# A two-layer convolution and state-space kernel on one core: the scan step is reordered on four engines, and TensorE multiplies zeros while it waits in the head

## The chip, the cores and the metric

The kernel runs on one core of a Trainium2 chip. The metric is the device time of one execution, in microseconds (us), lower is better. A profile shows one execution; its span runs from the first to the last instruction, and its own time is the span and what lies around it.

## The reference, cut to what matters

Input `x` is 16 x 64 x 32 x 32 in float32. Two residual layers follow each other, each behind a group normalisation over pairs of channels (32 groups of 64 channels):

```python
x = x + dct2d(groupnorm(x))                      # 32x32 DCT along both axes
x = x + ssm(groupnorm(x), weights)

# ssm, per image, u: 1024 tokens x 64 channels
z0, x0, z, xBC, dt = split(u @ in_proj_w.T)
dt  = softplus(dt + dt_bias)
xBC = silu(causal_conv4(xBC))                    # -> xs (4 heads x 16), B (32), C (32)
h_t = h_{t-1} * exp(dt_t * A) + dt_t * x_t * B_t # scan over the 1024 tokens
y   = (h_t . C_t + D * x_t) * silu(z)
y   = y * rsqrt(mean(y*y) + eps) * norm_w
out = concat([silu(z0) * x0, y]) @ out_proj_w.T
s   = sigmoid(relu(mean(out) @ se_w1.T + b1) @ se_w2.T + b2)
out = out * s                                    # a gate per channel
```

## The kernel before, in words

The 16 images are worked in eight pairs n = 0 to 7 (`PAIRS`), two images of 64 channels making 128 partitions. The 1024 tokens are cut in 8 chunks of 128 (index i or v), each of two sub-chunks of 64; the scan over sub-chunks is one VectorE scan (`state`, L564), and inside a chunk the decays are a matrix product (`diff`: logarithms by TensorE into a PSUM bank, exponential by ScalarE, product with C.B by VectorE or, for chunks 3 and 7, by GpSimd, `main` on each engine). A half s is 512 tokens.

It is a software pipeline with the order written out by hand, one instruction stream to each engine, and semaphores between them. `step(n)` on each engine does the scan of pair n, the front (norms, DCT, projections) of pair m = n + 1, and the end (root mean square, output product, gate) of pair n - 1. Nothing reorders at run time: an instruction that waits holds back all that stands behind it on its engine.

The names that the change touches:

- `norm1`, `norm2`: the group statistics of the first and second layer, 128 x 2 products on TensorE (L899, L900); on ScalarE `norm1` and `norm2` (L734, writes `u`) apply them. In between are VectorE `norm_var` (L405, L407), GpSimd `norm` (L334) and VectorE `norm_shift` (L412).
- `dct1`, `dct2` (L914, L920): 512-column float32 products into `fa`; `dct_out` (L468) transposes the result out of `fa`.
- `project_dt`, `project_z0`, `project_x0`, `project_z`, `project_xbc` (L928 to L959) read `u`; the last reads `uu`, four shifted copies of `u` that SyncE's queue copies (`shift`, L259 to L262). `sums` (L967) are the decay sums.
- `decay_to` (L1043) fills `bsm`, `decay_exp` (L788) takes the exponential; `state_y` (L1029) is the part of y from earlier sub-chunks, in 32 x 32 tiles; `main` (L1079) the part from the same chunk; `main_late` the second sub-chunks.
- `diff_banks` names the four PSUM banks that the `diff` of chunks 0 to 3 (and 4 to 7) go round.
- `out_product` (L1123), `out_sum` (L819), `out_mean` (L613), `out_gates1` (L1129), `out_relu` (L618), `out_gates2` (L1133), `out_exp` (L824) and `out_gated` (L628) end pair n - 1.

The head, before the loop, runs pair 0 alone: `dct1(0)`, `norm1(0)`, `dct2(0)`, `norm2(0)`, then the projections. A float32 product of TensorE stands in the trace as two matmul passes.

Of the kernel before, what the change touches and what calls it, by code (L numbers as in the profile page):

```python
# [21 lines left out]
BATCH, CH, SIDE = 16, 64, 32  # L22
# [65 lines left out]
def build(nc, x, const, weight, lrows, rrows, hrows, out):  # L88
# [3 lines left out]
    with ExitStack() as ctx:  # L92
# [71 lines left out]
        bb = ps("bb", [P, 2, HALF])  # L164
        diff_banks = bb[:, 0, :], bb[:, 1, :], bsm[:, :], fa[:, 1, :]
        entering = bsm[:, 0:STATE * LINKS].rearrange("p (a k) -> p a k", k=LINKS)
        dt_ps = fsm[:, 128:128 + CHUNKS * SIDE]
        se1_ps, se2_ps = fsm[0:32, 16:17], fsm[:, 17:18]
        sums_ps = bsm[:, 0:GCOLS]
# [152 lines left out]
        @block.gpsimd  # L322
        def _(pool):
            nc.gpsimd.memset(rms_eps[:, :], RMS_EPS)
            nc.gpsimd.memset(mhalf[:, :], -0.5).then_inc(res_free[0], 16)
            nc.gpsimd.memset(st_dec[:, :, :], 0.0).then_inc(res_free[1], 16)
            nc.gpsimd.memset(e_ch[:, 0:SUB], 0.0)
# [64 lines left out]
        def _(dve):  # L392
# [243 lines left out]
            def step(n, p, k):  # L636
# [11 lines left out]
                if later(n):  # L648
                    y_norm(n - 1, 0)
                state(n)  # L650
                if later(n):
                    y_norm(n - 1, 1)
                dct_out(m)
                main(n, range(0, 2))
                if later(n):
                    out_mean(n - 1)
                state_y(n, 0)
                main(n, range(2, 3))
                if later(n):
# [59 lines left out]
        def _(act):  # L719
# [95 lines left out]

            def out_sum(n):
                for s in range(2):
                    act.wait_ge(o_done, 2 * n + s + 1)
                    nc.scalar.activation(out_of(n)[:, s * HALF:(s + 1) * HALF], out_bank(n, s), ACT.Identity,  # L819
                                         accum_out=osum[:, s:s + 1]).then_inc(o_ready, 1)  # L820

# [52 lines left out]
            y_rms(PAIRS - 2, 0)  # L874
            y_rms(PAIRS - 2, 1)
            cb(PAIRS - 1)
            direct(PAIRS - 1, 1)
            decay_exp(PAIRS - 1, 0)
            main(PAIRS - 1, range(0, 2))
            decay_exp(PAIRS - 1, 1)  # L880
            main(PAIRS - 1, range(2, 5))
            out_sum(PAIRS - 2)
            main(PAIRS - 1, range(5, 8))
            y_square(PAIRS - 1, 0)
# [3 lines left out]
            out_exp(PAIRS - 2)  # L888
            out_sum(PAIRS - 1)
            out_exp(PAIRS - 1)  # L890

        @block.tensor
        def _(pe):
            pe.wait_ge(const_loaded, 16)
            mm = nc.tensor.matmul

            def norm(m, g):
# [7 lines left out]
            def norm2(m):  # L905
                if later(m):
                    pe.wait_ge(se_exp, m - 1)
                norm(m, 1)
# [22 lines left out]
            def project_z0(m, s):  # L931
                if s == 0:
                    pe.wait_ge(dct_ready, m + 1)
                elif later(m):
                    pe.wait_ge(g_ready, products(m - 1, 4))
                mm((fa, bb)[s][:, 0, :], W["z0"], u[:, s * HALF:(s + 1) * HALF], start=True, stop=True).then_inc(z0_done, 1)

            def project_x0(m, s):
                if s == 0:
                    pe.wait_ge(l_ready, CHUNKS * m)  # L940
                elif later(m):
                    pe.wait_ge(g_ready, products(m - 1, 5))
                mm((fa, bb)[s][:, 1, :], W["x0"], u[:, s * HALF:(s + 1) * HALF], start=True, stop=True).then_inc(x0_done, 1)  # L943
# [18 lines left out]
            def sums(m):  # L962


                pe.wait_ge(gate_ready, m + 1)
                pe.wait_ge(e_ready, 2 * m)
                mm(bsm[:, 0:GCOLS], C["suf"], g_a[:, :], start=True, stop=True)  # L967
# [45 lines left out]

            def state_y(n):

                pe.wait_ge(st_ready, n + 1)
                if n == PAIRS - 1:
                    pe.wait_ge(yn_ready, 4 * n)
                for s in range(2):
                    if later(n) and n < PAIRS - 1:  # L1020
                        pe.wait_ge(o_ready, 2 * n - 1 + s)
                    for j in range(1 - s, CHUNKS):
                        q = s * CHUNKS + j
                        for b in range(2):
                            for half in range(2):
                                at = (1 - b) * CH + half * STATE
                                r = slice(at, at + STATE)
                                y_at = b * CH + half * STATE
                                last = mm(ba[y_at:y_at + STATE, s, j * SUB:(j + 1) * SUB], st_t[r, q - 1, :],  # L1029
                                          (ct if at == BROW[b] else xbc)[b][r, q * SUB:(q + 1) * SUB], start=True, stop=True)  # L1030
                    last.then_inc(yi_done, 1)

            def decay_to(n, s):

                if s == 0:
                    pe.wait_ge(drows_loaded, DROWS_SENT * n + DROWS_SENT)
                    pe.wait_ge(st_ready, n + 1)
# [10 lines left out]
            def diff(n, v):  # L1048

                if v == 0:  # L1050
                    pe.wait_ge(cbs0_ready, n + 1)
                if v == 1:
                    pe.wait_ge(cbs_ready, n + 1)
                if v == 2:
                    pe.wait_ge(e_ready, 2 * n + 2)
                if v == 3 and n + 1 < PAIRS:
                    pe.wait_ge(dct_ready, n + 2)
                if v >= 4:
# [76 lines left out]
            def step(n, p):  # L1135
# [50 lines left out]
            pe.wait_ge(setup_done, 8)  # L1186
# [20 lines left out]
            cb(PAIRS - 1, 1)  # L1207
            state(PAIRS - 1, 1)
            out_product(PAIRS - 2, 0, 0)
            decay_to(PAIRS - 1, 0)  # L1210
            diff(PAIRS - 1, 0)
            diff(PAIRS - 1, 1)
            decay_to(PAIRS - 1, 1)
            state_y(PAIRS - 1)
            diff(PAIRS - 1, 2)
            diff(PAIRS - 1, 3)
            main(PAIRS - 1, range(0, 4))
            out_product(PAIRS - 2, 0, 1)
# [116 lines left out]
```

## Time and profile before

| what | value |
|---|---|
| median of 3 runs | 397.27 us (397.01 to 402.16) |
| the profiled execution's own time | 396.02 us |
| its span | 394.2 us |
| mean granted TensorE clock | 0.894 of 2.4 GHz |
| TensorE matmul busy | 342.0 us, 87% |
| VectorE, ScalarE, GpSimd busy | 65%, 50%, 24% |

A busy share is a mean over the span: it tells which engine is near its limit, not which wait ends last in a stage. The views used are the page's busy shares and slices, a table by stage (from the start of one state scan to the next), the waits of TensorE, and the instructions in order of time.

### The profile page before, as it was taken

How to read it: one execution, taken by the hardware profiler on the slowest of the kernel's cores; microseconds unless marked ns; L12 is line 12 of the kernel's file. 1: busy time of each engine (PE TensorE's matmuls, PEld its weight loads, DVE VectorE, ACT ScalarE, POOL GpSimd, SP SyncE). 2: the span in 40 equal slices, each digit the busy share in tenths (PEclk: the TensorE clock that was granted, in tenths of full speed). 3: DMA queues.
4: the chain of work that ended last, by engine and by line, in shares of the span. 5: the costliest groups of instructions: out<-in, count | busy, mean ns of one | idle time of the engine just before them, and what ended most of it. 6: DMA issues, size and time to landing. Idle time of an engine off the chain costs nothing. (4 is left out here: it accounts for less than half of the span.)

```text
span 394.2 us, 11448 instructions
## 1 busy us (share of the span) xinstructions
PE 342.0 (87%) x5008; PEld 193.9 (49%) x5008; DVE 254.7 (65%) x506; ACT 198.9 (50%) x329; POOL 93.9 (24%) x99
## 2 busy tenths in 40 slices
PE   3469987999799998999999988999799988987773
PEld 1134654565544754465644754465544754545430
DVE  3744676658557786668457786668647785637534
ACT  1033554475536655474536655474636654483531
POOL 2400244003420234003420234003520234002500
PEclk9759996999879998999779998999879996999855
DMA  8852215110260225111260225111330225020202
GB/s 280 187 133 72 58 37 117 46 34 5 58 161 14 78 57 121 43 35 57 58 162 13 79 57 117 46 33 59 77 90 13 78 55 111 2 59 33 58 0 106
DMA packets 21265, 28.58 MB, mean 72 GB/s; under 512 B 15328, under 2 KB 15328, under 8 KB 21216
## 3 DMA queue, kind: packets, MB, share of 16 engines
q1 hardware_dynamic: 21216, 27.86, 26.9%
q8 instruction: 39, 0.64, 0.7%
q14 instruction: 10, 0.08, 0.1%
HBM read 8.19 MB, written 4.19 MB: 31 GB/s over the span
## 5 line engine op out<-in xcount | busy, mean ns | idle before, releaser
L1079 PE MATMUL ba<-gmat,xdt 64*32 64x64 f32 x2048 | 46.9, 237 | 13.7 <-DVE gmat L587 11.0
L1079 PEld LDWEIGHTS ba<-gmat,xdt 64*32 64x32 f32 x2048 | 34.5, 116 | 40.5 <-issue 24.8
L334 POOL TENSOR_TENSOR gs<-gs,mhalf 128x1 f32<-128x1 f32 x16 | 8.8, 548 | 133.6 <-DVE gs L407 133.6
L348 POOL TENSOR_TENSOR xdt<-xbt,g_dt 128x256 f32<-128x256 f32 x32 | 22.1, 716 | 74.9 <-DVE xd L556 74.9
L958 PE MATMUL fa<-uu,conv_w 128*128 128x512 f32 x64 | 34.1, 614 | 0.0
L959 PE MATMUL fa<-uu,conv_w 128*128 128x512 f32 x64 | 32.6, 591 | 0.0
L587 DVE TENSOR_TENSOR gmat<-bb,cbs 128x512 f32<-128x512 f32 x32 | 21.3, 686 | 17.1 <-ACT bb L795 16.9
L769 ACT ACTIVATE xbc<-fa,wgt 128x512 f32<-128x512 f32 x32 | 21.7, 679 | 13.2 <-PE fa L959 13.2
L362 POOL TENSOR_TENSOR gmat<-gmat,cbs 128x512 f32<-128x512 f32 x16 | 20.3, 1267 | 32.1 <-ACT gmat L795 32.1
L339 POOL TENSOR_TENSOR x<-x_in,x 128x1024 f32<-128x1024 f32 x7 | 16.5, 2360 | 39.3 <-DVE x L468 39.3
L764 ACT ACTIVATE zs<-fa 128x512 f32<-128x512 f32 x16 | 9.6, 597 | 29.0 <-PE fa L948 29.0
L607 DVE TENSOR_TENSOR ystack<-yg,ba 64x512 f32<-64x512 f32 x32 | 21.4, 669 | 3.2 <-ACT ba L814 2.7
L734 ACT ACTIVATE u<-x,gs 128x1024 f32<-128x1024 f32 x8 | 9.9, 1241 | 26.3 <-DVE gs L412 26.3
L914 PE MATMUL fa<-wt,cst 128*128 128x512 f32 x32 | 17.6, 677 | 6.3 <-DVE wt L438 6.3
L534 DVE TENSOR_TENSOR mlp<-z0s,fa 128x512 f32<-128x512 f32 x8 | 5.5, 688 | 24.2 <-PE fa L943 24.2
L788 ACT ACTIVATE e_ch<-bsm 128x448 f32<-128x448 f32 (+1 forms) x16 | 9.1, 567 | 23.9 <-PE bsm L1043 23.9
L1010 PE MATMUL bsm<-xbt,xd 64*64 64x32 f32 x480 | 17.0, 220 | 4.6 <-DVE xd L556 4.6
L357 POOL TENSOR_TENSOR td<-td,e_ch 128x512 f32<-128x512 f32 x16 | 20.7, 1296 | 0.0
L1010 PEld LDWEIGHTS bsm<-xbt,xd 64*64 64x64 f32 x480 | 15.2, 134 | 11.1 <-DVE xd L556 10.6
L959 PEld LDWEIGHTS fa<-uu,conv_w 128*128 128x128 f32 x64 | 12.1, 189 | 15.4 <-issue 15.4
L1112 PE MATMUL ba<-ysq,cst 128*128 128x512 f32 x32 | 17.4, 664 | 2.6 <-ACT ysq L806 2.6
L920 PE MATMUL fa<-ht,cst 128*128 128x512 f32 x32 | 17.1, 659 | 2.6 <-DVE ht L460 2.6
(144 smaller groups left out, 751.9 us busy)
## 6 DMA issues: line engine op xcount, KB each, us to landing
uu<-u SPq DMA_DIRECT2D x32, 256.0 KB, 4.0
x_in<-in_x SPq DMA_DIRECT2D x8, 512.0 KB, 5.4
ystack<-mlp SPq DMA_DIRECT2D x16, 256.0 KB, 3.9
out<-res SPq DMA_DIRECT2D x8, 512.0 KB, 3.1
rrow<-in_rrows SPq DMA_DIRECT2D x4, 512.0 KB, 8.9
ct<-xbc SPq DMA_DIRECT2D x16, 128.0 KB, 2.3
wgt<-in_weight SPq DMA_DIRECT2D x1, 803.5 KB, 6.3
cst<-in_const SPq DMA_DIRECT2D x1, 520.0 KB, 4.5
```

The lines of the kernel that those rows point to most:

```text
L348: nc.gpsimd.tensor_tensor(xdt[:, b, :, :, at:at + HDIM], turned_x(b)[:, :, odd::2, :], per_head(g_dt[:, :], b)[:, :, odd::2, :], ALU.mult)\
L357: nc.gpsimd.tensor_tensor(td[:, cols], td[:, cols], e_ch[:, cols], ALU.add).then_inc(td_ready, 1)
L362: nc.gpsimd.tensor_tensor(gmat[v][:, :, :, :], gmat[v][:, :, :, :], cbs[:, :, v, :].unsqueeze(2).to_broadcast([P, 2, HEADS, SUB]), ALU.mult)\
L587: nc.vector.tensor_tensor(gmat[v][:, :, :, :], diff_banks[v % 4].rearrange("p (b h i) -> p b h i", b=2, h=HEADS), cbs[:, :, v, :].unsqueez ...
L607: nc.vector.tensor_tensor(ystack[b][r, cols], yg[r, cols], ba[r, s, :], ALU.mult)\
L769: nc.scalar.activation(xbc[b][:, s * HALF:(s + 1) * HALF], fa[:, s, :], ACT.Silu, bias=W[f"convb{b}"]).then_inc(xbc_ready, 1)
L914: last = mm(fa[:, s, :], C["dct"], wt[:, s * HALF:(s + 1) * HALF], start=True, stop=True)
L958: mm(fa[:, s, :], conv_w[:, b, 0, :], uu[:, b, s * HALF + 2:s * HALF + 2 + HALF], start=True, stop=False)
L959: mm(fa[:, s, :], conv_w[:, b, 1, :], uu[:, b, s * HALF:s * HALF + HALF], start=False, stop=True)\
L1010: last = mm(entering[(1 - b) * CH:(2 - b) * CH, :, 2 * k + t], xd2[r, b, k, :], xbt[b][r, k, at:at + STATE], start=True, stop=True)
L1079: last = mm(ba[r:r + 2 * HDIM, s, j * SUB:(j + 1) * SUB], xdt[steps, b, i, pair, odd * 2 * HDIM:(odd + 1) * 2 * HDIM], gmat[i][steps, b, 2 ...
L1112: mm(ba[:, s, :], C["batch"], ysq[:, s * HALF:(s + 1) * HALF], start=True, stop=True).then_inc(yss_done, 1)
```

## The change

The head. `st_dec` is cleared first on GpSimd, and TensorE multiplies this 128 x 480 tile of zeros by itself into `ba`, whose content is not used there: three times before `dct1(0)` (ahead of the wait for the constants), once after `norm1(0)`, five times after `dct2(0)`, twice after `norm2(0)`.

The step, on TensorE: `diff` 0 and 1 go ahead of `dct2`; the two halves of `out_product` are split, the first between `decay_to` 0 and 1, the second behind the first half of `state_y`, which is split too; `main` 0 and 1 run ahead of the second half of `state_y`; `norm2(m)` moves from behind `main` 2 to ahead of it; the gate products come later; the `x0` product of half 0 goes ahead of the last `main_late`. Bank 2 and 3 of `diff` are exchanged, the gate products go into `fa` rather than `fsm`; the wait for the gate's exponential moves from `norm2` to `project_z0`.

The step, on VectorE: `dct_out` goes ahead of the second `y_norm`, `out_mean` behind the first `state_y`, `norm2_stats` ahead of `main` 2, `out_relu` behind `norm_var`. On ScalarE: `direct(n, 1)` goes to the front, `main` 0 and 1 ahead of the first `decay_exp`, the halves of `out_sum` are split, `norm2` runs behind `main` 5 and `out_exp` behind `norm2`. The last pair is changed in the same manner.

```diff
-        diff_banks = bb[:, 0, :], bb[:, 1, :], bsm[:, :], fa[:, 1, :]
+        diff_banks = bb[:, 0, :], bb[:, 1, :], fa[:, 1, :], bsm[:, :]
-        se1_ps, se2_ps = fsm[0:32, 16:17], fsm[:, 17:18]
+        se1_ps, se2_ps = fa[0:32, 0, 0:1], fa[:, 0, 1:2]
...
 # VectorE step
                 state(n)
+                dct_out(m)
                 if later(n):
                     y_norm(n - 1, 1)
-                dct_out(m)
                 main(n, range(0, 2))
+                state_y(n, 0)
                 if later(n):
                     out_mean(n - 1)
-                state_y(n, 0)
+                norm2_stats(m)
                 main(n, range(2, 3))
+                state_y(n, 1)
+                norm_var(m, 1)
                 if later(n):
                     out_relu(n - 1)
-                norm2_stats(m)
-                state_y(n, 1)
-                norm_var(m, 1)
                 main(n, range(4, 5))
...
 # ScalarE step
+                direct(n, 1)
                 cb(n)
+                main(n, range(0, 2))
                 decay_exp(n, 0)
-                main(n, range(0, 2))
                 if later(n):
-                    out_sum(n - 1)
+                    out_sum(n - 1, 0)
                 decay_exp(n, 1)
-                main(n, range(2, 4))
+                main(n, range(2, 3))
+                if later(n):
+                    out_sum(n - 1, 1)
+                main(n, range(3, 6))
+                norm2(m)
                 if later(n):
                     out_exp(n - 1)
-                direct(n, 1)
-                main(n, range(4, 5))
-                norm2(m)
-                main(n, range(5, 8))
+                main(n, range(6, 8))
...
 # TensorE
+            def keep_busy(times):
+                zeros = st_dec[:, :, :].rearrange("p a k -> p (a k)")
+                for _ in range(times):
+                    mm(ba[:, 0, 0:STATE * LINKS], zeros[:, 0:P], zeros, start=True, stop=True)
...
                 state(n, 1)
+                diff(n, 0)
+                diff(n, 1)
                 dct2(m)
                 decay_to(n, 0)
-                diff(n, 0)
-                diff(n, 1)
                 if later(n):
                     out_product(n - 1, 1 - p, 0)
+                decay_to(n, 1)
+                diff(n, 2)
+                state_y(n, 0)
+                if later(n):
                     out_product(n - 1, 1 - p, 1)
-                decay_to(n, 1)
-                state_y(n)
-                diff(n, 2)
                 diff(n, 3)
+                main(n, range(0, 2))
+                state_y(n, 1)
+                norm2(m)
                 if later(n):
                     out_gates1(n - 1)
-                main(n, range(0, 1))
+                main(n, range(2, 4))
                 if later(n):
                     out_gates2(n - 1)
-                main(n, range(1, 3))
-                norm2(m)
-                main(n, range(3, 4))
                 main_late(n, 0)
...
                 main(n, range(6, 8))
                 project_x0(m, 1)
+                project_x0(m, 0)
                 main_late(n, 1)
-                project_x0(m, 0)
...
+            pe.wait_ge(res_free[1], 16)
+            keep_busy(3)
+            pe.wait_ge(const_loaded, 16)
             dct1(0)
             norm1(0)
+            keep_busy(1)
             dct2(0)
+            keep_busy(5)
             norm2(0)
+            keep_busy(2)
             pe.wait_ge(weight_loaded, 16)
```

## Rows read from the trace of the kernel before

**Rows 1.** The page: busy shares, and the granted clock in 40 slices, in tenths.

```profile
PE 342.0 (87%) x5008; PEld 193.9 (49%) x5008; DVE 254.7 (65%) x506; ACT 198.9 (50%) x329; POOL 93.9 (24%) x99
PEclk9759996999879998999779998999879996999855
```

**Rows 2.** Stages 0 to 6: length; PE, PEld, DVE, ACT, POOL busy; granted clock; DMA.

```profile
50.72:93.15 42.43, 38.99 (x615) 22.73 (x616) 28.02 (x55) 23.23 (x36) 11.21 (x11) 0.92 0.19 48
93.15:137.69 44.54, 41.40 (x627) 24.00 (x628) 31.10 (x62) 24.76 (x41) 11.19 (x11) 0.92 0.26 69
137.69:181.33 43.64, 40.65 (x627) 23.32 (x628) 31.77 (x63) 24.75 (x41) 11.22 (x11) 0.96 0.27 71
181.33:226.56 45.23, 43.00 (x627) 25.14 (x628) 31.08 (x62) 24.76 (x41) 11.20 (x11) 0.89 0.26 68
226.56:270.26 43.70, 40.48 (x627) 23.22 (x628) 31.76 (x62) 24.76 (x41) 11.22 (x11) 0.96 0.27 70
270.26:314.67 44.41, 41.22 (x627) 23.51 (x628) 31.14 (x62) 24.75 (x41) 11.22 (x11) 0.92 0.22 57
314.67:359.04 44.37, 39.52 (x620) 22.53 (x622) 26.12 (x55) 23.88 (x41) 10.66 (x10) 0.92 0.23 58
```

**Rows 3.** Waits of TensorE: us in total, times, longest us.

```profile
PE ba L1079 <- DVE gmat L587: 11.0, 9, 1.8
...
PE bsm L1043 <- DVE st_t L568: 5.0, 8, 1.4
...
PE fsm L1133 <- DVE se L618: 1.7, 4, 0.5
```

**Rows 4.** Instructions in order of time, 0 to 75 us: start, length, engine.

```profile
0.80 0.50 POOL L326 MEMSET st_dec<- 128x480 f32 x1
...
6.31 3.75 PE L914 MATMUL fa<-wt,cst 128*128 128x512 f32 x4 [6.31 <-DVE wt L438]
...
13.19 3.19 PE L920 MATMUL fa<-ht,cst 128*128 128x512 f32 x4 [2.56 <-DVE ht L460]
...
16.49 1.25 DVE L468 STREAM_TRANSPOSE x<-fa 128x1024 f32<-128x1024 f32 x1 [1.06 <-PE fa L920]
...
20.88 0.59 PE L899 MATMUL fsm<-mv,cst 128*128 128x2 f32 x2 [4.50 <-DVE mv L399]
...
24.65 1.08 PE L928 MATMUL fsm<-u,wgt 128*32 128x256 f32 x8 [2.77 <-ACT u L734]
...
25.67 2.07 PE L936 MATMUL fa<-u,wgt 128*128 128x512 f32 x2
...
33.74 0.33 PE L967 MATMUL bsm<-g_a,cst 128*128 128x64 f32 x2
...
34.37 1.12 PE L958 MATMUL fa<-uu,conv_w 128*128 128x512 f32 x2
...
45.15 1.98 PE L914 MATMUL fa<-wt,cst 128*128 128x512 f32 x4
```

**Rows 5.** TensorE's instructions in order of time, step 4.

```profile
183.65 0.38 PE L1043 MATMUL bsm<-lrow,head_rows 128*64 128x448 bf16 x2 [0.51 <-DVE st_t L568]
183.83 0.63 PE L1067 MATMUL bb<-rrow,lrow 128*64 128x256 bf16 x8
...
197.65 0.65 PE L1079 MATMUL ba<-gmat,xdt 64*32 64x64 f32 x16 [0.59 <-DVE gmat L587]
```

**Rows 6.** ScalarE's instructions in order of time, step 4.

```profile
180.34 0.60 ACT L781 ACTIVATE cbs<-bb 128x512 f32<-128x512 f32 x1 [1.73 <-PE bb L995]
...
185.49 0.60 ACT L819 ACTIVATE o<-ba 128x512 f32<-128x512 f32 x1
...
195.15 1.24 ACT L734 ACTIVATE u<-x,gs 128x1024 f32<-128x1024 f32 x1 [2.29 <-DVE gs L412]
196.30 0.57 ACT L795 ACTIVATE bb<-bb 128x512 f32<-128x512 f32 x1
```

**Rows 7.** The page: DMA issues of `uu`, KB each, us to landing.

```profile
uu<-u SPq DMA_DIRECT2D x32, 256.0 KB, 4.0
```

More of the change, by code:

```diff
@@ L323, in _ @@
         def _(pool):
+            nc.gpsimd.memset(st_dec[:, :, :], 0.0).then_inc(res_free[1], 16)
             nc.gpsimd.memset(rms_eps[:, :], RMS_EPS)
             nc.gpsimd.memset(mhalf[:, :], -0.5).then_inc(res_free[0], 16)
-            nc.gpsimd.memset(st_dec[:, :, :], 0.0).then_inc(res_free[1], 16)
             nc.gpsimd.memset(e_ch[:, 0:SUB], 0.0)
@@ L814, in y_rms, with out_sum @@
                 nc.scalar.activation(ba[:, s, :], ba[:, s, :], ACT.Exp, scale=-0.5).then_inc(yr_ready, 1)
[L816 to L820, printed above, removed]
+            def out_sum(n, s):
+                act.wait_ge(o_done, 2 * n + s + 1)
+                nc.scalar.activation(out_of(n)[:, s * HALF:(s + 1) * HALF], out_bank(n, s), ACT.Identity,
+                                     accum_out=osum[:, s:s + 1]).then_inc(o_ready, 1)
             def out_exp(n):
@@ L875, in _ @@
             y_rms(PAIRS - 2, 1)
+            direct(PAIRS - 1, 1)
             cb(PAIRS - 1)
-            direct(PAIRS - 1, 1)
+            main(PAIRS - 1, range(0, 2))
             decay_exp(PAIRS - 1, 0)
-            main(PAIRS - 1, range(0, 2))
             decay_exp(PAIRS - 1, 1)
-            main(PAIRS - 1, range(2, 5))
-            out_sum(PAIRS - 2)
-            main(PAIRS - 1, range(5, 8))
+            out_sum(PAIRS - 2, 0)
+            main(PAIRS - 1, range(2, 6))
+            out_sum(PAIRS - 2, 1)
+            main(PAIRS - 1, range(6, 8))
             y_square(PAIRS - 1, 0)
@@ L888, in _ @@
             out_exp(PAIRS - 2)
-            out_sum(PAIRS - 1)
+            out_sum(PAIRS - 1, 0)
+            out_sum(PAIRS - 1, 1)
             out_exp(PAIRS - 1)
@@ L893, in _ @@
         def _(pe):
-            pe.wait_ge(const_loaded, 16)
             mm = nc.tensor.matmul
+            def keep_busy(times):
+                zeros = st_dec[:, :, :].rearrange("p a k -> p (a k)")
+                for _ in range(times):
+                    mm(ba[:, 0, 0:STATE * LINKS], zeros[:, 0:P], zeros, start=True, stop=True)
             def norm(m, g):
@@ L905, in norm2 @@
             def norm2(m):
-                if later(m):
-                    pe.wait_ge(se_exp, m - 1)
                 norm(m, 1)
@@ L933, in project_z0 @@
                     pe.wait_ge(dct_ready, m + 1)
+                    if later(m):
+                        pe.wait_ge(se_exp, m - 1)
                 elif later(m):
@@ L938, in project_x0 @@
             def project_x0(m, s):
[L939 to L942, printed above, removed]
+                if later(m):
+                    pe.wait_ge(g_ready, products(m - 1, 6 - s))
                 mm((fa, bb)[s][:, 1, :], W["x0"], u[:, s * HALF:(s + 1) * HALF], start=True, stop=True).then_inc(x0_done, 1)
@@ L965, in sums @@
                 pe.wait_ge(gate_ready, m + 1)
-                pe.wait_ge(e_ready, 2 * m)
+                pe.wait_ge(l_ready, CHUNKS * m)
                 mm(bsm[:, 0:GCOLS], C["suf"], g_a[:, :], start=True, stop=True)
@@ L1012, in state, with state_y @@
                 last.then_inc(s_done, 1)
-            def state_y(n):
-                pe.wait_ge(st_ready, n + 1)
+            def state_y(n, s):
+                if s == 0:
+                    pe.wait_ge(st_ready, n + 1)
                 if n == PAIRS - 1:
                     pe.wait_ge(yn_ready, 4 * n)
[L1019 to L1031, printed above, removed]
+                elif later(n):
+                    pe.wait_ge(o_ready, 2 * n - 1 + s)
+                for j in range(1 - s, CHUNKS):
+                    q = s * CHUNKS + j
+                    for b in range(2):
+                        for half in range(2):
+                            at = (1 - b) * CH + half * STATE
+                            r = slice(at, at + STATE)
+                            y_at = b * CH + half * STATE
+                            last = mm(ba[y_at:y_at + STATE, s, j * SUB:(j + 1) * SUB], st_t[r, q - 1, :],
+                                      (ct if at == BROW[b] else xbc)[b][r, q * SUB:(q + 1) * SUB], start=True, stop=True)
+                last.then_inc(yi_done, 1)
             def decay_to(n, s):
                 if s == 0:
-                    pe.wait_ge(drows_loaded, DROWS_SENT * n + DROWS_SENT)
                     pe.wait_ge(st_ready, n + 1)
@@ L1051, in diff @@
                     pe.wait_ge(cbs0_ready, n + 1)
+                    pe.wait_ge(drows_loaded, DROWS_SENT * n + DROWS_SENT)
                 if v == 1:
                     pe.wait_ge(cbs_ready, n + 1)
-                if v == 2:
+                if v == 2 and n + 1 < PAIRS:
+                    pe.wait_ge(dct_ready, n + 2)
+                if v == 3:
                     pe.wait_ge(e_ready, 2 * n + 2)
-                if v == 3 and n + 1 < PAIRS:
-                    pe.wait_ge(dct_ready, n + 2)
                 if v >= 4:
@@ L1208, in _ @@
             state(PAIRS - 1, 1)
+            diff(PAIRS - 1, 0)
+            diff(PAIRS - 1, 1)
             out_product(PAIRS - 2, 0, 0)
             decay_to(PAIRS - 1, 0)
-            diff(PAIRS - 1, 0)
-            diff(PAIRS - 1, 1)
             decay_to(PAIRS - 1, 1)
-            state_y(PAIRS - 1)
+            state_y(PAIRS - 1, 0)
             diff(PAIRS - 1, 2)
             diff(PAIRS - 1, 3)
+            state_y(PAIRS - 1, 1)
             main(PAIRS - 1, range(0, 4))
```

## The prediction

> **What bounds the kernel now.** I read the busy shares first, then the table by stage, then TensorE's waits, then the instructions in order of time in the head and in one step. The busy shares put TensorE first, 87% against 65% of VectorE [rows 1]: the reader is to see that a gain has to come out of TensorE's time, by filling its waits or by raising its clock. The table by stage gives steps of 42.43 to 45.23 us, of which TensorE is busy all but 2.2 to 4.9 [rows 2]. The waits that repeat are three: 1.4 us or less for the transposed state, eight times, 5.0 in total; up to 1.8 before the same-chunk products, 11.0 in total; up to 0.5 before the second gate product [rows 3]. The order of time shows each in its place. The first stands behind `dct2`, with two `diff` right after it [rows 5]. The second has a cause on ScalarE: `u` (1.24 us) sits ahead of the exponential of chunk 5 [rows 6], `u` itself waits 2.29 for the statistics, and TensorE's next product waits for what VectorE makes of that exponential [rows 5].
>
> The clock is the other half. It has two levels, and the table by stage gives each step's mean: 0.96 in steps of 43.64 and 43.70 us, 0.92 in 44.37 to 44.54 (without step 0, which has no older pair to finish), 0.89 in 45.23 [rows 2]. Twice (1 - clock) of the length is the time at 1.2 GHz: 45 us over the seven steps. From 0.96 to 0.92 this time grows by 3.6 us and the step by 0.75: one us at the low level costs about 0.21 us, so that all of it is worth some 9.5 us.
>
> The head is slow as well. The first DCT takes 3.75 us, the same product in step 0 takes 1.98 [rows 4], although the slices show a high grant at the very start [rows 1]. The products take the full length of the low level long before the record shows it; I believe the durations. The Trainium skill (TensorE: Matmul & The Clock Gate, Part 1: The HAM clock gate) says that the throttled state is the default and that activity releases it, which the 3.75 us bears out and the record of the first slice does not.
>
> **The change, part by part: the head.** The zero tile is cleared in 0.50 us [rows 4], now first, so TensorE can begin at about 1.3 us. A 512-column pass costs 3.75 / 4 = 0.94 at the low level and 1.98 / 4 = 0.50 at the high one [rows 4]; 480 columns are 0.88 and 0.46, a product of two passes 1.76 and 0.93. Three of them end at 6.6 at worst against a DCT that starts at 6.31: 0.3 late if nothing speeds up on the way, nothing if it does. One product (0.93) lies in the 2.56 us wait for `dct2`, five (4.6) in the 4.50 us wait for `norm2`, two (1.9) in the 2.77 us wait for `u` [rows 4]. These waits are their cover; at the low level five cost 8.8 and two 3.5, and 4.3 + 0.75 of that sticks out. A clear of 0.50 us that comes earlier delays GpSimd's two small constants by as much, and they are not read before the first norm, some 10 us on.
>
> With the clock up, `dct1` gives 3.75 - 1.98 = 1.8, `dct2` 3.19 - 1.98 = 1.2, the small products of `norm2` some 0.4. VectorE's weight set-up, which ends 1.06 us ahead of the transposition at 16.49 [rows 4], moves with its predecessor by 1.8, so that the transposition comes 1.8 + 1.06 = 2.9 to 3.0 earlier. From `project_dt` (24.65) to `sums` (33.74) are 9.1 us; four 512-column products there at 2.07 each [rows 4] become 0.99, but the chain of the gates, ScalarE's table and `z0` behind `project_dt` does not shrink, so I count 3.0 and not 4.3. That is 6.4. It meets the copies of `u`: 4.0 us to land [rows 7], issued one after another, so some 6.9 from `u` to the last; `project_xbc` starts 9.8 after `u` now (34.37 less 24.6), so the slack is 2.9 and the stretch cannot shrink by more. The initial loads share the queue then. I take 5.5. Ends: 6.4, and a loss of 0.3 + 4.3 + 0.75 = 5.4 if the clock does not rise.
>
> The skill speaks against this part: the same page and section puts the cost of the ramp at under 1% of a typical span, an estimate of 3.9 us here. The sum below would be 1.6 us less of a gain by it. The 1.8 + 1.2 + 3.0 from the rows says more; I keep the rows.
>
> **The steps, seven of them.** *State wait.* Two `diff` (0.63 us with their tail, about 0.44 of issue) move ahead of `dct2`, into the 0.51 us wait [rows 5]. They need the rows of the decays, for which the first `decay_to` shows no wait 2 us later [rows 5], and the `cbs` copy that ScalarE finishes at 180.94 [rows 6], just in time. Gain 0.4.
>
> *Chunk 5.* `u` now follows the exponential of chunk 5, and `norm2` goes ahead of `main` 2. The wait of up to 1.8 us (0.6 in step 4, where the low clock fills the time) has its cause removed [rows 3, 5, 6]. What is late next is chunk 6, whose exponential stands behind `u`; but TensorE has `project_dt` and two `z0` products ahead of it, over 2 us. Gain 1.2 to 1.8.
>
> *Gate product.* `out_gates2` comes after `main` 3, some 1.5 us behind its sum: gain 0.3 (up to 0.5 in [rows 3]).
>
> *Waits added.* `state_y` of half 0 needs `out_sum` of half 0, which takes 0.60 and its accumulator 0.21 [rows 6] behind an output product that itself comes right after the first `decay_to` (183.65 [rows 5]): by my count TensorE arrives some 0.4 us early. Behind it stand the second output product, `diff` 3 and `main`. `main` 0 needs VectorE's first `state_y`, behind two `gmat`: 0.2. `norm2` needs statistics that on VectorE are behind `out_mean`, which needs both halves of `out_sum`: by my count 0.1 of slack. Bounds together: 0.4 to 1.5 us.
>
> *Moves at no cost.* `direct` (half the partitions, ahead of `cb` on ScalarE) lies in the 1.73 us wait there [rows 6]; without that cover it costs its 1.15. `dct_out` ahead of `y_norm` swaps two VectorE operations of like length; the later `y_norm` is read by the second output product, which is later still. SyncE's queue has no new issue; its copies of `mlp` wait for the second output product, 1.5 us later than now, and are issued well ahead of `u`. The copies of `u` start earlier by as much as `u`; 6.9 us from `u` to landing stays inside the roughly 8 us of TensorE work between them.
>
> The terms are 0.4 + 1.6 + 0.3 less 0.6, 1.7, and writing one step out in full, each instruction at the earliest time its engine and its waits allow, at the high clock for old and new, gives 2.9 (it also closes gaps that the idle column hides in the drain of the product before). I take 2.4, between the two. Ends 1.0 (waits added at 1.5) and 2.9. Seven steps: 16.8 (7 to 20).
>
> **The clock in the steps.** The stretch of small tiles and waits from `state_y` to `project_dt`, in which the clock falls in all seven steps, gets some 2 us shorter and has an output product in its midst. I assume that two fifths of the 45 us go: at 0.21 that is 3.8, less what a tighter step feels more: 3.0. Ends: 10 (all gone) and -3.
>
> **The last pair** gains about 0.5: chunk 5's exponential no longer stands behind an `out_sum`. Ends -1 and 1.5.
>
> Sum: 5.5 + 16.8 + 3.0 + 0.5 = 25.8 off the 396.02 of the profiled execution, 370.2. The median of the runs is 1.25 above that execution; so 371.5.
>
> **The rivals.** *Another wait takes the place.* If `norm2` or `state_y` stalls for 1.5 us, the step gains 1.0: 396.02 - 5.5 - 7 - 0.5 + 1.25 = 384. For: four waits with less than half a us of slack in one chain. Against: VectorE is 65% busy [rows 1].
>
> *The zeros do not lift the clock, or it falls back between them.* The head loses up to 5.4 instead of gaining 5.5: 371.5 to 382.5 by degree, 379 likely. For: after the first DCT the clock in the slices does not stay up [rows 1]. Against: from 31 us on it does, once TensorE is filled without a gap.
>
> *The clock stays up in the steps.* With 2.9 a step, 10 for the clock and 6.4 in the head: 396.02 - 38 + 1.25 = 359.
>
> *The reordering does not do what it says* (the steps keep their length because TensorE's instructions, not its waits, set it): only the head is left, 391. Against: 2.2 to 4.9 us of every step without a product [rows 2].
>
> *Slower.* The fall of the clock moves, and the low stretch comes to lie on the wide products. From `project_dt` to `sums` six of them take 2.07 instead of 0.99 each [rows 4], 6.5 us a step; less the 2.4 gained and the 1.4 that the low stretch costs now, 2.7 a step, 19 in seven, less 6 for head and end: 396.02 + 13 + 1.25 = 410. It decides once the wide products bear more than about 4.7 us of extra time a step (2.4 + 1.4 + 6 / 7). For: step 4, at 0.89, is the longest [rows 2]. Against: these wide products are what stands before each rise.
>
> **How the numbers follow.** Forecast 0.60; another wait 0.13; head not lifted 0.11; clock stays up 0.07; reordering idle 0.06; slower 0.03. Two per cent, about what a measurement of this kernel tells from no change, is 7.9 us: 389.3 to 405.2. The first four are faster, less some of the second's tail: 0.88; same 0.09; slower 0.03. The forecast's own range is 364 to 379; with bounds and rivals 360 to 388, which leaves out the last two and half of the fast one.
>
> **What would show it.** `dct1` at 2 us and no low clock between 10 and 31 us; `sums(0)` near 28; steps of 40 to 42 us; no wait over 0.5 before `main` 5; `state_y` waiting for `out_sum`. Wrong if steps stay near 44, with a new line among TensorE's waits, or if the clock's mean in the steps falls.

## The result, and the profile after

The changed kernel takes 372.94 us (median of 4 runs, 372.25 to 375.35) against 397.14 for the kernel before beside it: a ratio of 0.9374, 95% interval 0.9288 to 0.9459. It is faster. The forecast was 371.5, with a range of 360 to 388. In what follows each ratio is to runs of the kernel before on the same chip; its interval leaves disturbed runs out, so it need not be the quotient of the medians. A profile shows one execution: those of e2, e3, e12 and e13 are the longest of their runs.

The profiled execution took 372.25 us, 23.8 less than the 396.02 of the one before. Cut at the eight state scans of VectorE, the difference lies so:

| stretch | before, us | after, us | less | forecast |
|---|---|---|---|---|
| start to scan 0 (head) | 50.72 | 46.42 | 4.30 | 5.5 |
| scan 0 to scan 7 (seven steps) | 308.32 | 289.30 | 19.02 | 16.8 + 3.0 |
| scan 7 to the end (last pair) | 35.16 | 34.75 | 0.41 | 0.5 |
| span | 394.2 | 370.5 | 23.7 | 25.8 |

The page of the changed kernel answers to [rows 1] and [rows 7]: busy shares, clock slices, and landing time of the copies of `u`.

```profile
PE 341.4 (92%) x5030; PEld 195.0 (53%) x5030; DVE 255.3 (69%) x506; ACT 200.5 (54%) x329; POOL 94.0 (25%) x99
PEclk9899999999999996999899998999789999996856
uu<-u SPq DMA_DIRECT2D x32, 256.0 KB, 4.7
```

TensorE's busy time looks unchanged (342.0, now 341.4), but 11.45 us of the new sum are zeros: its own work takes 12.0 us less. In the seven steps 7.3 of the 19.0 us are shorter busy time and 11.7 are time without a product. The table by stage, in the columns of [rows 2]:

```profile
46.42:84.80 38.38, 36.65 (x618) 21.85 (x616) 29.19 (x55) 23.53 (x36) 11.21 (x11) 1.00 0.21 52
84.80:125.32 40.52, 38.79 (x630) 22.87 (x628) 31.39 (x62) 24.96 (x41) 11.20 (x11) 1.00 0.29 76
125.32:168.49 43.17, 41.86 (x630) 24.16 (x628) 30.67 (x63) 24.93 (x41) 11.23 (x11) 0.92 0.27 71
168.49:210.22 41.73, 40.49 (x630) 23.43 (x628) 31.48 (x62) 24.92 (x41) 11.22 (x11) 0.96 0.28 74
210.22:251.79 41.57, 40.30 (x630) 23.59 (x628) 31.00 (x62) 24.92 (x41) 11.22 (x11) 0.96 0.28 74
251.79:294.70 42.91, 41.72 (x630) 24.03 (x628) 31.01 (x63) 24.92 (x41) 11.23 (x11) 0.92 0.23 59
294.70:335.72 41.02, 38.14 (x620) 23.10 (x618) 26.80 (x55) 23.71 (x40) 10.66 (x10) 0.96 0.25 62
```

Read the clock beside the length: 40.52 at 1.00, 41.57 and 41.73 at 0.96, 42.91 and 43.17 at 0.92. Twice (1 - clock) of the lengths adds up to 24 us at the low level; it was 45.

TensorE's waits, in the columns of [rows 3] (three dots stand for lines left out):

```profile
PE ba L1085 <- issue: 2.5, 5, 0.9
PE ba L1035 <- ACT o L818: 2.5, 6, 0.4
...
PE ba L1085 <- DVE gmat L587: 0.6, 1, 0.6
...
PE fa L1139 <- DVE se L618: 0.3, 1, 0.3
```

The chunk-5 wait, 11.0 us before, is 0.6; that of the transposed state, 5.0 before, is gone; the gate product's, 1.7 before, is 0.3, at the end of the program. `state_y` waits 0.4 for `out_sum` six times. The first line is a kind of wait that the forecast does not name: "issue", a gap with no semaphore behind it. The kernel before has as much of it, 2.4 us:

```profile
PE ba L1079 <- issue: 1.5, 4, 0.7
PE bb L1067 <- issue: 0.9, 1, 0.9
```

The head of the changed kernel in order of time, columns as in [rows 4]:

```profile
0.73 0.50 POOL L324 MEMSET st_dec<- 128x480 f32 x1 [0.29 <-POOLq L1342]
...
1.28 4.36 PE L903 MATMUL ba<-st_dec 128*128 128x480 f32 x6 [1.28 <-POOL st_dec L324]
...
6.73 1.95 PE L920 MATMUL fa<-wt,cst 128*128 128x512 f32 x4 [1.09 <-DMA cst<-in_const]
...
8.89 1.05 PE L903 MATMUL ba<-st_dec 128*128 128x480 f32 x2
...
11.59 3.63 PE L926 MATMUL fa<-ht,cst 128*128 128x512 f32 x4 [1.65 <-DVE ht L460]
15.05 4.19 PE L903 MATMUL ba<-st_dec 128*128 128x480 f32 x10
...
23.66 1.12 PE L944 MATMUL fa<-u,wgt 128*128 128x512 f32 x2
...
29.38 0.33 PE L973 MATMUL bsm<-g_a,cst 128*128 128x64 f32 x2
30.09 1.10 PE L964 MATMUL fa<-uu,conv_w 128*128 128x512 f32 x2
```

The first DCT takes 1.95 (3.75 in [rows 4]), though it starts 0.42 later, on its constants. The second does not follow: behind an idle 1.65 us it runs at the low level for most of its 3.63, longer than the 3.19 before. From 23.66 on the wide products take about 1.0 each where they took 2.07, and `sums` starts at 29.38 instead of 33.74.

Step 4 of the changed kernel on TensorE, which answers to [rows 5]. Steps are counted from 0 here, as in "step 0"; by that count [rows 5] and [rows 6], which call theirs step 4, show step 3, the stage from 181.33:

```profile
210.05 0.63 PE L1073 MATMUL bb<-rrow,lrow 128*64 128x256 bf16 x8
210.61 1.98 PE L926 MATMUL fa<-ht,cst 128*128 128x512 f32 x4
212.52 0.38 PE L1048 MATMUL bsm<-lrow,head_rows 128*64 128x448 bf16 x2
...
214.77 0.21 PE L1035 MATMUL ba<-ct,st_t 32*32 32x64 f32 x1 [0.42 <-ACT o L818]
...
222.96 1.29 PE L1085 MATMUL ba<-gmat,xdt 64*32 64x64 f32 x56 [0.43 <-issue]
```

and on ScalarE, which answers to [rows 6]:

```profile
217.87 1.08 ACT L795 ACTIVATE bb<-bb 128x512 f32<-128x512 f32 x2
221.50 1.24 ACT L734 ACTIVATE u<-x,gs 128x1024 f32<-128x1024 f32 x1 [2.56 <-DVE gs L412]
```

Two `diff` lie ahead of `dct2`, and `decay_to` follows it without a wait. The exponentials of chunks 4 and 5 end 2.5 us before `u` starts, which waits 2.56 for its statistics (2.29 in [rows 6]).

### The profile page after: what moved, and what is told of

It is laid out like the page before. It is cut to its first block and busy times, and to the rows that moved or that the text cites. A ratio compares the mean times of both kernels' runs of the same rounds, so it can differ in the third digit from the quotient of the medians.

```text
span 370.5 us, 11492 instructions
## 1 busy us (share of the span) xinstructions
PE 341.4 (92%) x5030; PEld 195.0 (53%) x5030; DVE 255.3 (69%) x506; ACT 200.5 (54%) x329; POOL 94.0 (25%) x99
## 5 line engine op out<-in xcount | busy, mean ns | idle before, releaser
L1085 PE MATMUL ba<-gmat,xdt 64*32 64x64 f32 x2048 | 43.8, 231 | 5.0 <-issue 2.5
L1085 PEld LDWEIGHTS ba<-gmat,xdt 64*32 64x32 f32 x2048 | 33.5, 114 | 27.8 <-issue 25.8
L795 ACT ACTIVATE bb<-bb 128x512 f32<-128x512 f32 x32 | 17.4, 581 | 7.3 <-PE bb L1073 7.2
L1001 PE MATMUL bb<-ct,xbc 128*64 128x64 f32 x512 | 19.1, 230 | 0.0
L1035 PE MATMUL ba<-ct,st_t 32*32 32x64 f32 x480 | 16.7, 215 | 2.5 <-ACT o L818 2.5
```

What stands on the lines that cost most here:

```text
L1085: last = mm(ba[r:r + 2 * HDIM, s, j * SUB:(j + 1) * SUB], xdt[steps, b, i, pair, odd * 2 * HDIM:(odd + 1) * 2 * HDIM], gmat[i][steps, b, 2 ...
```

## The experiments

Theories at the outset: the steps gain by the three waits (T1); or the head's zeros and the clock carry the gain (T2). The first set undoes or does one part alone.

**e1, the zeros alone.** The kernel before with the cleared tile first and the eleven products in the head.

```diff
+            pe.wait_ge(res_free[1], 16)
+            keep_busy(3)
             pe.wait_ge(const_loaded, 16)
             dct1(0)
             norm1(0)
+            keep_busy(1)
             dct2(0)
+            keep_busy(5)
             norm2(0)
+            keep_busy(2)
```

> The kernel before with the products of zeros in the head and the zero tile cleared first, the steps as they were. My theory: the zeros raise TensorE's clock in the head, the first DCT takes 2 us, and the head gets 4 to 5 us shorter (4.3 between the starts of the first state scan before and after), the steps nothing: 392 to 393.5 us, ratio 0.988 to 0.991. Rival A, the head's gain came from the reordered first step: under 1 us, 396 to 397. Rival B, the clock does not fall back after the first DCT this time: 6 us, 391.

Measured: 402.23 us (400.55 to 405.38), ratio 1.0135, 1.0061 to 1.0208: slower, by some 1%. The head gained its part (scan 0 at 46.17). The steps lost 10.0: they sum to 318.4 instead of 308.3. Three of them, with one of the others between, in the table by stage:

```profile
88.45:136.38 47.93, 44.30 (x627) 25.79 (x628) 31.10 (x63) 24.76 (x41) 11.21 (x11) 0.86 0.24 64
136.38:180.02 43.64, 40.44 (x627) 23.20 (x628) 31.79 (x63) 24.76 (x41) 11.22 (x11) 0.96 0.27 71
180.02:228.07 48.05, 44.49 (x627) 25.57 (x628) 31.11 (x63) 24.76 (x41) 11.21 (x11) 0.86 0.25 64
228.07:275.67 47.60, 44.33 (x627) 25.56 (x628) 31.19 (x62) 24.77 (x41) 11.20 (x11) 0.86 0.25 64
```

and TensorE's waits that are put down to no releaser:

```profile
PE ba L1033 <- issue: 2.1, 1, 2.1
PE bsm L1071 <- issue: 2.0, 1, 2.0
PE fsm L1133 <- issue: 1.7, 1, 1.7
PE ba L1083 <- issue: 1.4, 2, 0.8
```

Each long step has one such wait, on three different lines. Neither theory holds a reason for it: no instruction of the steps was touched.

**e2, the reordering alone.** The changed kernel without the four `keep_busy` calls.

> The changed kernel without the products of zeros. My theory: the seven steps keep their 19 us and the end its 0.4, the head is that of before: 377 to 378.5 us, ratio 0.949 to 0.953. Rival, part of what the steps gained came from the head (a clock raised earlier, another place of the falls): 381 to 386.

Measured: 364.22 to 371.23 us, ratio 0.9231, 0.9130 to 0.9332. It was expected to be slower than the whole change and is if anything faster: the zeros do not carry the gain. In the profiled executions the head is 4.47 later without the zeros, the steps 4.1 shorter (285.2) and the tail 1.4 shorter (33.36): the zeros gave 4.47 and the rest took 5.5 back. The intervals overlap, so whether they gain or cost 1% in sum is not settled; that they do not add what the head gains is.

**e3, one of the waits alone.** The kernel before with the exponential of chunk 5 ahead of `u`.

```diff
-                main(n, range(4, 5))
+                main(n, range(4, 6))
                 norm2(m)
-                main(n, range(5, 8))
+                main(n, range(6, 8))
```

> The kernel before with one edit on ScalarE: the exponential of chunk 5 ahead of u. My theory: the wait of up to 1.8 us before the products of chunk 5 goes, 1.2 to 1.6 us a step, seven steps: 386 to 389 us. Rival: u comes 0.6 us later and TensorE, which has nothing else to do, waits for u before project_dt instead, so that 0.5 to 0.9 a step is left: 390.5 to 393.5. Second rival: the waits are filled time at a low clock anyway and the clock takes it back: 396 to 397.

Measured: 388.00 us (386.99 to 389.81), ratio 0.9759, 0.9699 to 0.9818, which is 9.6 us or 1.4 a step; T1's term was 1.2 to 1.8. The wait for `gmat` goes from 11.0 to 1.0. Its stages, one at each clock:

```profile
180.69:224.42 43.73, 41.93 (x627) 24.29 (x628) 31.69 (x63) 24.76 (x41) 11.21 (x11) 0.92 0.27 70
224.42:264.99 40.57, 38.79 (x627) 22.82 (x628) 32.14 (x62) 24.76 (x41) 11.22 (x11) 1.00 0.29 76
264.99:310.13 45.14, 42.99 (x627) 25.13 (x628) 31.50 (x62) 24.76 (x41) 11.21 (x11) 0.89 0.22 56
```

From 1.00 to 0.92 the low time is 7.0 us and the step 3.2 longer; to 0.89 it is 9.9 and 4.6. That is 0.46 us for each us at the low level, where the forecast read 0.21 from the kernel before. But each of the two slow steps also holds one of the waits without a releaser, 0.86 and 0.76 us, and the fast one none; without them 0.34 and 0.37 are left. The stages of the kernel before hold up to 0.9 of such waits, and the same correction turns 0.21 into 0.13 to 0.15.

**e4, the same edit undone in the changed kernel.** `u` stands ahead of chunk 5 again, and the exponential of the gate with it.

```diff
-                main(n, range(3, 6))
+                main(n, range(3, 5))
                 norm2(m)
                 if later(n):
                     out_exp(n - 1)
-                main(n, range(6, 8))
+                main(n, range(5, 8))
```

> The changed kernel with that one edit undone: u and the gate's exponential ahead of the exponential of chunk 5. My theory: the wait before the products of chunk 5 returns with 1.3 to 1.7 us a step: 382 to 385 us. Rival: what removed that wait is norm2 coming earlier on TensorE, with u ready long before: under 0.5 a step, 373 to 376.

Measured: 383.32 us (379.82 to 384.85), ratio 0.9637, 0.9565 to 0.9708. Against 0.9374 this is 2.6% or 10.4 us; the steps sum to 303.4 instead of 289.3. By the medians e3 and e4 agree from both sides, 9.6 and 10.4; by the steps of the profiled executions they are 6.0 and 14.1, so the size is known to within a factor of two. Nor is it all the wait that was expected back: the wait for `gmat` is 3.8 in total here, and the time at the low level in the steps is 45 us against 24.

**e5, the two `diff` ahead of `dct2` alone**, in the kernel before.

```diff
                 if v == 0:
                     pe.wait_ge(cbs0_ready, n + 1)
+                    pe.wait_ge(drows_loaded, DROWS_SENT * n + DROWS_SENT)
...
+                diff(n, 0)
+                diff(n, 1)
                 dct2(m)
                 decay_to(n, 0)
-                diff(n, 0)
-                diff(n, 1)
```

> The kernel before with one edit on TensorE: diff 0 and 1 ahead of the second DCT product, into the wait for the state. My theory: 0.4 us a step, eight times: 393 to 394.5 us. Rival: the wait for the state stays as it is and the two diff were hidden behind ScalarE's exponentials anyway: 396 to 397.

Measured: 405.73 us (400.90 to 407.81), ratio 1.0171, 1.0087 to 1.0256: slower, by some 2%. The wait for the state did go, and something larger came in:

```profile
PE ba L1080 <- issue: 4.7, 4, 1.7
...
PE bb L1068 <- issue: 2.5, 2, 2.0
PE bsm L1043 <- DVE st_t L568: 1.4, 1, 1.4
PE bsm L1068 <- issue: 0.5, 1, 0.5
```

5.0 us in eight waits have become 1.4 in one (the last pair's), the other kind 7.7. So the trace shows that the move removes this wait; what it is worth in time alone this run cannot tell.

**What the "issue" waits have in common.** I numbered TensorE's instructions (products, weight loads and the semaphore instructions that the trace records) in the order of time. In the kernel before these waits in the steps stand in front of numbers 1986, 3266, 4546, 8386 and 8642; in e1 of 1986, 4546, 5826, 7106 and 8386; in the changed kernel of 2242, 3522, 4802, 6082 and 7362; in e5 the same within one. All leave 194 when divided by 256. A step has some 1260 of them, nearly five times 256, so the place moves little from step to step. The page has a queue for it:

```profile
q8 instruction: 39, 0.64, 0.7%
```

This is the kernel before: 39 transfers of 0.64 MB, 16.4 kB each, as many as its 10,016 products and loads make blocks of 256. By the trace's DMA records one starts at 98.9 there and lasts 1.3 us, and the wait behind it ends at 101.95; in e1 one starts at 94.3 and the wait ends at 97.29, each some 3.0 later. In all runs the waits of the steps that stand at these places end 2.2 to 3.3 us behind the start of a transfer. The two waits, first before and then e1, in order of time:

```profile
101.95 0.30 PE L1067 MATMUL bb<-rrow,lrow 128*64 128x256 bf16 x1 [0.88 <-issue]
```

```profile
97.29 0.24 PE L1033 MATMUL ba<-ct,st_t 32*32 32x64 f32 x2 [2.08 <-issue]
```

Theory F: TensorE waits for its next block of instructions, and where the block ends in the `state_y` products of 32 by 32 (240 instructions in 1.8 us by the trace) it runs dry. The eleven zero products are 44 instructions; they move the end of every block of the program by 44. The Trainium skill (Runtime: NRT & Kernel Launch, Instruction fetch mechanics) describes blocks of 16 KiB, 256 instructions, that the engine fetches by itself, the crossing "mostly hidden". The blocks agree with the 194s. "Mostly hidden" agrees with the kernel before, where five crossings of 39 cost 2.4 us in the steps, and not with e1, where one costs 2.08. The rival, C: it is the clock, whose falls were shifted by the warmer head. The next runs keep the instructions and drop their work, or the other way round.

**e8, the shift without the work.** e1 with the eleven products cut to one column.

```diff
-                    mm(ba[:, 0, 0:STATE * LINKS], zeros[:, 0:P], zeros, start=True, stop=True)
+                    mm(ba[:, 0, 0:1], zeros[:, 0:P], zeros[:, 0:1], start=True, stop=True)
```

> The kernel before with the eleven products of zeros of the head, each cut to one column: the same 44 instructions of TensorE, next to no work. Theory of the fetch: what made the head-only kernel slower is that 44 instructions more move the places where TensorE waits for its next 256 instructions, into the dense small tiles of the steps. Then the steps are as long as in the head-only kernel (318 us for seven, waits of 2 us without a releaser) and the head as long as before: 404 to 408 us. Rival, the warm head itself puts the low clock elsewhere in the steps: steps as before, 396 to 398.

Measured: 406.01 us (404.48 to 407.26), ratio 1.0217, 1.0164 to 1.0270. With a cold head (scan 0 at 51.53) the steps sum to 316.1, the waits stand again at 194 modulo 256, the longest 1.69. They sum to 5.3 us against 2.4 before, and the low clock in the steps to 63 us against 45, although nothing warmed the head. F holds; C, as a cause of its own, falls, and the clock's falls come along with the shift.

**e9, the same cut in the changed kernel.**

> The changed kernel with the same cut to one column. Theory of the fetch: the steps keep the waits of the changed kernel (0.4 to 0.9 us each at the same instruction), the head loses its warmth: 375 to 379 us. Rival, the warm head lengthens the steps: as without the products, 368 to 371.

Measured: 377.01 us (374.47 to 379.64), ratio 0.9490, 0.9421 to 0.9558. Scan 0 comes at 49.68 instead of 46.42: what the multiplying itself is worth. The steps are 38.39, 40.36, 43.35, 41.71, 41.58, 42.91, 41.02, sum 289.32: those of the changed kernel (289.30) within 0.2 each, where e2, without the 44 instructions, has 285.2. The ratios of e9 and e2 lie further apart, 2.6%, and their intervals do not meet.

**e11, the shift made whole.** e1 with 53 more products of one column and 32 rows, so that the head adds 256 instructions.

```diff
+            def pad(times):
+                zeros = st_dec[:, :, :].rearrange("p a k -> p (a k)")
+                for i in range(times):
+                    r, c = ((64, 0), (96, 32), (0, 64), (32, 96))[i % 4]
+                    mm(ba[c:c + 32, 0, 0:1], zeros[r:r + 32, 0:32], zeros[r:r + 32, 0:1], start=True, stop=True)
...
             keep_busy(3)
+            pad(16)
...
             norm1(0)
+            pad(15)
             keep_busy(1)
             dct2(0)
+            pad(8)
             keep_busy(5)
             norm2(0)
+            pad(14)
             keep_busy(2)
```

> The head-only kernel with 53 more products of one column in 32 x 32 tiles in the same waits: 44 + 212 = 256 instructions, so that the boundaries of 256 fall in the steps where they fell before the change. Theory of the fetch: the seven steps are back at 306 to 311 us with waits under 1 us at the boundary, the head keeps 4 to 5.5 us of its gain: 391 to 394 us, ratio 0.985 to 0.992. Rival, the head's work or heat is what lengthens the steps: 400 to 404 as in the head-only kernel.

Measured: 392.30 us (391.04 to 393.74), ratio 0.9858, 0.9813 to 0.9902. Instructions that compute nothing took e1 from 1.0135 to 0.9858. The steps sum to 310.1 (318.4 in e1), and the head, at 44.95, gives 5.8: the zeros' own gain, with the steps left nearly as they were.

**e10, more and shorter products.** The changed kernel with 36 products of 160 columns (9, 6, 15 and 6), 144 instructions, so that the clock has less chance to fall in the head.

> The changed kernel with 36 products of zeros of 160 columns in place of 11 of 480 (9, 6, 15 and 6 in the four places; the second place has twice the columns): 144 instructions in place of 44, so that the boundary of 256 falls 100 instructions earlier in each step. Theory: the head keeps its clock through the second DCT and gains 5.5 to 6, and the boundaries fall where the instructions before them last longer, with waits under 0.3 us: 363 to 367 us. Rival A, the place of the boundary is of no weight: 370 to 373 (only the second DCT gains). Rival B, the new place is worse: waits over 1 us, 374 or more.

Measured: 372.09 us (368.31 to 374.07), ratio 0.9337, 0.9236 to 0.9438: not told apart from the changed kernel. The head gains (scan 0 at 45.01), the steps 3.1 (286.2), the last pair loses 2.7 (37.46); issue waits of up to 1.1 us lie on other lines and come to 4.5 in the steps. Missed: 144 is no better place than 44.

**e6, one more product behind `norm1`**, `keep_busy(2)` for `keep_busy(1)`.

> The changed kernel with two products of zeros behind norm1 in place of one, 48 instructions in all. Theory: the clock no longer falls before the second DCT, which takes 2.0 us and not 3.6, 1.5 us off the head; steps as in the changed kernel (289 us): 370 to 372.5. Rival, the clock falls all the same: 372.5 to 374.

Measured: 369.51 us (367.24 to 371.32), ratio 0.9276, 0.9229 to 0.9324. No low clock in the head, scan 0 at 45.23. The steps sum to 286.0, 3.3 less than expected, with issue waits of 1.6 us against 2.5.

**e12, e6 and whole blocks.** e6 with `pad` as in e11 (16, 14, 8, 14): 52 products, 256 instructions with the twelve of the zeros.

> The changed kernel with two products of zeros behind norm1 in place of one, and 52 products of one column: 256 instructions in all, the boundaries as in the kernel without products. Theory: the steps of that kernel (285 us) and the warm head (scan of step 0 at 45 us): 363 to 367 us, the fastest. Rival, the low clock in the steps and not the boundary decides and takes it back: 369 to 373.

Measured: 363.28 us (362.08 to 367.19), ratio 0.9144, 0.9093 to 0.9195. It differs from e6 by instructions without work, on the same chip, and the intervals lie apart: 1.3%. Five of its stages, and its issue waits, of which the second is in the head:

```profile
85.14:125.03 39.89, 38.84 (x630) 22.93 (x628) 31.77 (x63) 24.96 (x41) 11.24 (x11) 1.00 0.30 77
125.03:166.60 41.57, 40.48 (x630) 23.73 (x628) 31.05 (x63) 24.92 (x41) 11.24 (x11) 0.96 0.28 74
166.60:209.48 42.88, 41.85 (x630) 24.13 (x628) 31.10 (x63) 24.93 (x41) 11.23 (x11) 0.92 0.27 72
209.48:249.34 39.86, 39.00 (x630) 23.07 (x628) 31.81 (x63) 24.96 (x41) 11.23 (x11) 1.00 0.29 77
249.34:288.94 39.60, 38.76 (x630) 22.93 (x628) 31.94 (x63) 24.85 (x41) 11.24 (x11) 1.00 0.25 64
```

```profile
PE ba L1091 <- issue: 0.8, 4, 0.3
PE fa L926 <- issue: 0.6, 1, 0.6
```

This is the version that beats both kernels; from e2, which has no zeros at all, it is not told apart (0.9130 to 0.9332). Its head did not come out as expected: in the profiled execution scan 0 comes at 46.75 and not at 45, because `project_xbc` waits for the copies of `u`:

```profile
30.43 1.10 PE L970 MATMUL fa<-uu,conv_w 128*128 128x512 f32 x2 [1.82 <-DMA uu<-u]
```

**e13, another place.** e12 with 38 products in `pad`, 200 instructions in all.

> As the realigned one, with 38 products of one column: 200 instructions in all. The boundary then falls behind main 5, ahead of the wide products, and the 256 instructions before it hold main_late, which last the longest of any in the dense part by my count (3.9 us). Theory: waits at the boundary under 0.3 us, steps of 283 to 286: 362 to 367. Rival, other pages of the same step get shorter by as much: 368 to 373.

Measured: 366.37 us (363.30 to 370.83), ratio 0.9168, 0.9113 to 0.9223, not told apart from e12. Its issue waits are two, of 1.50 and 0.90, in steps 5 and 6, where under 0.3 was expected. So 256 is not the only good number; 44 is a bad one in e1, and a middling one in the changed kernel. That the place matters is shown; which place is good was foretold right for 256 and not for 144 and 200.

## Why the prediction was right, and where it was not

**The bound and the waits: right.** The three waits of TensorE that repeat went as written [rows 3]. Chunk 5 was put at 1.2 to 1.8 a step; by the medians e3 measures 1.4 alone, and e4, undoing it, 1.5. The state wait and the gate product were not priced by a run of their own: e5 drowned in the other kind of wait. The wait added at `state_y` was put at 0.4 and is 0.42 in six steps. The copies of `u` (4.7 us to land now, against 4.0 [rows 7]) held nothing up in the changed kernel; that the head runs into them, as the prediction feared, shows in e12 with 1.82 us.

**The head: 5.5 forecast, 4.30 measured.** The term that failed is `dct2`, 1.2: the clock fell back ahead of it, the rival "falls back between them" in part, and it took 3.63 instead of 1.98. It failed in this execution and not by the program: e4 has the same head, instruction for instruction, and the same idle 1.65 us, and there the clock stayed up.

```profile
11.36 1.98 PE L926 MATMUL fa<-ht,cst 128*128 128x512 f32 x4 [1.65 <-DVE ht L460]
```

Where the clock stayed up, scan 0 came 5.8 earlier (e11, e4), 5.5 (e6), and 4.0 in e12, which waits for the copies. Of the prediction's signs, "no low clock between 10 and 31 us" failed with `dct2`, and the steps spread wider than its 40 to 42 us, from 38.4 to 43.2.

**A step: 2.4 forecast, about 2.9 by the working below.** The low clock's price in the changed steps is read from e12: 39.8 at 1.00, 41.57 at 0.96 (3.3 us low), 42.88 at 0.92 (6.9): some 0.45 for each us. Take from every step its issue wait and its low time, at 0.21 before and 0.45 after. Before, 41.0, 42.2, 42.7, 42.4, 43.0, 42.9, 42.3 are left, after 38.4, 39.6, 39.6, 39.8, 39.6, 39.5, 39.5: 20.5 in seven, 2.9 each. That was the forecast's other value, from the step written out in full; going halfway back to the sum of single waits was the mis-sized step. No step before ran at 1.00, so the split rests on carrying its 0.21 down to there; with the 0.15 that is left without the issue waits it would be 23.2, or 3.3 each. By the medians some 10 of these us are chunk 5 (e3, e4); for the rest, the state wait, the gate product and the gaps that the full writing-out closes, no run shows a part alone.

**The clock in the steps: 3.0 forecast, about -1.2 measured.** The low time fell by 21 us of 45, near the two fifths assumed. Its price did not hold: 45 us at 0.21 were 9.5, 23.7 at 0.45 are 10.7. The likely reason, argued from these rows and not tested, is that the 0.21 was read from a kernel whose low clock ran partly into a wait: the wait for `gmat` is 1.8 in the steps at 0.96 and 0.59 in the one at 0.89 [rows 2, 5], though at 0.92 it is 1.0 to 1.8. With that wait gone a us at the low level costs 0.34 to 0.37 in e3 and 0.45 in e12. The forecast's reason for its 3.0, "less what a tighter step feels more", named the effect, at 0.8 instead of some 5.7 (23.7 us at 0.24).

The terms come to 20.5 - 1.2 - 0.2 (issue waits, 2.4 before and 2.5 after) = 19.1 for the measured 19.02. The sum of 19.8 was close because one term was 3.7 too small and another 4.2 too large, which is luck.

**Not seen at all: the blocks of instructions.** The prediction counted the zeros' columns and not their 44 instructions. e9 against e2 shows what that cost: 4.1 us in the steps of the profiled executions, nearly all that the head won, and more by the ratios. In the kernel before the same 44 turn a gain into a loss (e1, e8); none of the rivals had such a mechanism. The rival "slower" put its price on the clock of the wide products, which fell no further: of the 28 passes of `project_z0` in the seven steps 24 lay at the low level before, 24 in e1 and 12 in the changed kernel.

**Open.** What starts a block's transfer: in the kernel before and in e1 it starts some 0.8 us behind the first `state_y`, though the block ends 44 instructions apart. Six of the seven waits of 1.5 us and more in the steps stand behind a transfer that starts late, 2.4 to 4.1 us after the place of the block before was passed; the 0.88 of the kernel before stands behind one that starts after 0.75. And which steps the clock falls in: in e12 two steps at 1.00 follow one at 0.92, with the same instructions in each. The issue waits go with it. The seven profiles with the reordered step and `u` behind chunk 5 (the changed kernel, e2, e6, e9, e10, e12, e13) have 49 steps; of the 29 with an issue wait 20 show a fall of the clock in their middle, of the 20 without, one does. Whether the wait makes the clock fall was not tested.

## What to carry to other kernels

Read the price of the low clock only from stages without a wait that can swallow it, and expect it to rise when the waits go. Before judging a small edit on an engine that issues over a hundred tiny instructions a microsecond, look for waits without a releaser and count their places modulo 256; an edit can lose there, far from itself, what it wins, and empty instructions can win it back. Products of zeros in a wait do raise the clock of what follows (1.95 us instead of 3.75 for the same product). With an idle stretch left between them and the work it may fall again: behind the same 1.65 us the next product took 3.63, 3.20 (e1) and 1.98 (e4).

## What the runs showed of the hardware

- A block boundary of TensorE's instruction stream cost up to 2.1 us in or right behind a run of 32-row products, and 10 us over the kernel in e1, with the clock's falls that came along: 65 us of low clock in the steps against 45.
- Behind an idle stretch of 1.65 us in the head the clock fell in the changed kernel and in e1 and not in e4, whose head is the changed kernel's; where the stretch was 0.50 to 1.30 (e6, e10, e11, e12, e13) `dct2` took 1.98 each time.
- 30 products of one column ahead of `dct1` and `dct2` cost the head of e12 no time that its waits did not hide: the two start at 6.71 and 11.56, with 6.73 and 11.59 in the changed kernel.
